# Graph network kernel: the half-group sums of the last loop are accumulated in three DRAM tables in turn, in place of two

### What does this kernel compute?

```python
h = jnp.maximum(_layernorm(x), 0.0)
x = x + _L0_gnn_ref(h, edge_index, W, a)        # att * h[src], summed by dst
h = jnp.maximum(_layernorm(x), 0.0)
# layer 1: row = src, col = dst
edge_input = jnp.concatenate([h[row], h[col], edge_attr], axis=-1)
messages = relu(edge_input @ W_weight + b_weight) * sigmoid(edge_input @ W_gate + b_gate)
x = x + jax.ops.segment_sum(messages, row, num_segments=12500)
```

### What was edited?

A third DRAM table, `later`, is made, and the sums of the halves go to x1, late and later in turn. The turn is fixed over 16 halves (8 groups): `table_of[h]` is h % 3, but for the last half, h = 15, which is 1 (by h % 3 it would be 0, and the next turn begins with 0). So the tables 0 and 2 take 5 of 16 halves, and table 1 takes 6. An add waits for the earlier add into its own table. SyncE zeroes `later` beside `late`. ScalarE may be V - 2 groups ahead in place of V - 1, since a table now comes round later. In the last addition ScalarE's queue loads a piece of `later` behind each of `late`, into buffers that are free by then (`sums_c`), and VectorE adds late and later first, then x1.

```diff
+        later = dram("later", [N + P, F])
...
+        table_of = [(h if h < 2 * V - 1 else 1) % 3 for h in range(2 * V)]
...
-        zeroed, added, sums_added = sem("zeroed"), sems("added", 2), sem("sums_added")
+        zeroed, added, sums_added = sem("zeroed"), sems("added", 3), sem("sums_added")
+        late_added = sem("late_added")
...
+        def sums_c(k):
+            at = (to_node, to_edge, msg, xt, t0, hot)[k % 6]
+            at = at[:].rearrange({3: "p a b -> p (a b)", 4: "p a b c -> p (a b c)"}[len(at.shape)])
+            return (at.bitcast(F32) if k % 6 == 5 else at)[:, 0:LC]
...
-                    sp.dma_start(late[bass.ds(i * ZERO, ZERO), :].rearrange("(p c) f -> p (c f)", c=2),
-                                 zeros[0:ZERO // 2, :]).then_inc(zeroed, 16)
+                    for table in (late, later):
+                        sp.dma_start(table[bass.ds(i * ZERO, ZERO), :].rearrange("(p c) f -> p (c f)", c=2),
+                                     zeros[0:ZERO // 2, :]).then_inc(zeroed, 16)
...
-            pool.wait_ge(zeroed, 16 * GU * passes)
+            pool.wait_ge(zeroed, 32 * GU * passes)
...
-            for a in range(2):
-                pool.dma_start(late[N + a * H:N + (a + 1) * H, :], zeros[0:H, 0:F]).then_inc(added[a], 16)
+            for k, empty in enumerate((late[N:N + H, :], late[N + H:N + P, :], later[N:N + P, :])):
+                pool.dma_start(empty, zeros[0:empty.shape[0], 0:F]).then_inc(added[k], 16)
...
                         for a in range(2):
-                            pool.wait_ge(added[a], 16 * q + 16)
+                            k = table_of[2 * s + a]
+                            pool.wait_ge(added[k], 16 * (table_of.count(k) * turn + table_of[:2 * s + a].count(k)) + 16)
                             pool.sem_inc(past_waits, 1)
-                            pool.dma_start((x1, late)[a][bass.ds(first[a], H), :], sums[s][a * H:(a + 1) * H, :],
-                                           accum_op=ALU.add).then_inc(added[a], 16)
+                            pool.dma_start((x1, late, later)[k][bass.ds(first[a], H), :], sums[s][a * H:(a + 1) * H, :],
+                                           accum_op=ALU.add).then_inc(added[k], 16)
                         pool.sem_inc(sums_added, 1)
-                for a in range(2):
-                    pool.wait_ge(added[a], 16 * (w * G + G) + 16)
+                for k in range(3):
+                    pool.wait_ge(added[k], 16 * table_of.count(k) * (w * GV + GV) + 16)
...
                 act.dma_start(sums_b(k), last_rows(late, k)).then_inc(both_in[k % 6], 16)
+                act.dma_start(sums_c(k), last_rows(later, k)).then_inc(both_in[k % 6], 16)
...
-            dve.sem_inc(sums_added, V - 1)
+            dve.sem_inc(sums_added, V - 2)
...
-                dve.wait_ge(both_in[k % 6], 32 * (k // 6 + 1))
+                dve.wait_ge(both_in[k % 6], 48 * (k // 6 + 1))
+                nc.vector.tensor_tensor(sums_b(k), sums_b(k), sums_c(k), ALU.add).then_inc(late_added, 1)
+                dve.wait_ge(late_added, k + 1)
                 nc.vector.tensor_tensor(sums_a(k), sums_a(k), sums_b(k), ALU.add).then_inc(both_added, 1)
```

### What does the profiler show before the change?

How to read it: one execution, slowest core, us unless ns; L and a number is a source line. 1 busy time by engine, 2 the same in 40 slices (tenths; PEclk the granted TensorE clock), 3 DMA queues, 4 the chain that set the end, 5 groups by cost and what they waited for, 6 DMA issues and landing times.

```text
span 5682.1 us, 128023 instructions
## 1 busy us (share of the span) xinstructions
PE 4160.4 (73%) x37279; PEld 3514.0 (62%) x37279; DVE 3335.4 (59%) x8023; ACT 1685.0 (30%) x3399; POOL 3658.9 (64%) x3929
## 2 busy tenths in 40 slices
PE   4777666666666666898888888888888678777773
PEld 3466665666666665487777777777777555555552
DVE  7998777777777777722222222222222189889884
ACT  2022222222222222433332233222332244444441
POOL 4677777777777776277777777777777723333332
PEclk8898888888888888999999999999999899999996
DMA  5233323333333323665555555555555588888886
GB/s 161 58 74 73 71 70 71 71 70 71 70 71 70 71 70 72 236 181 167 166 164 166 167 167 164 165 166 167 166 163 166 153 267 259 243 246 254 248 246 212
DMA packets 442962, 839.63 MB, mean 148 GB/s; under 512 B 121560, under 2 KB 262330, under 8 KB 442927
## 3 DMA queue, kind: packets, MB, share of 16 engines
q1 hardware_dynamic: 201263, 418.86, 25.3%
q0 software_dynamic: 179312, 386.22, 24.0%
q10 hardware_dynamic: 62352, 34.15, 2.0%
HBM read 538.87 MB, written 299.98 MB: 148 GB/s over the span
## 4 chain that ended last, share of the span: by engine, by line
POOL 45%; DMA 22%; issue 19%; PE 4%; DVE 4%; ACT 2%; POOLq 2%; ACTq 0%; SPq 0%; DVEq 0%
POOL parts L578 19%; POOL rows L560 13%; POOL gat L560 13%; DMA x<-xn 11%; DMA parts<-rows,sidx 6%; DMA late<-xn 3%; ACT rows L976 2%; PE ps L686 1%; PE ps L806 1%; PE ps L808 1%; DVE xn L1131 1%; DVE stats L1120 1%; DMA out_x<-rows 1%; POOLq L578 1%; PE ps L655 0%
## 5 line engine op out<-in xcount | busy, mean ns | idle before, releaser
L578 POOL DMA_INDIRECT parts<-rows,sidx x1664 | 1636.8, 984 | 519.1 <-issue 459.1
L730 PE MATMUL ps<-msg,to_node 128*128 128x128 f32 x3328 | 610.8, 360 | 685.3 <-DVE msg L1322 685.3
L806 PE MATMUL ps<-w_edge,gat 128*128 128x256 f32 x3328 | 1013.1, 387 | 2.0 <-DMA nodes_w<-table_b 2.0
L730 PEld LDWEIGHTS ps<-msg,to_node 128*128 128x128 f32 x3328 | 565.5, 265 | 707.1 <-issue 707.1
L808 PE MATMUL ps<-nodes_w,to_edge 128*128 128x256 f32 x3328 | 999.3, 382 | 0.0
L560 POOL DMA_INDIRECT gat<-table,sidx x832 | 791.2, 951 | 269.0 <-issue 256.0
L560 POOL DMA_INDIRECT rows<-table,sidx x832 | 791.7, 952 | 253.5 <-issue 253.2
L1410 DVE COPY rows<-srcf 128x8 f32 x208 | 41.5, 199 | 1516.1 <-DMA parts<-rows,sidx 1516.0
L976 ACT ACTIVATE rows<-ps 128x512 f32<-128x512 f32 x832 | 434.8, 603 | 1478.3 <-DMA parts<-rows,sidx 1397.8
L808 PEld LDWEIGHTS ps<-nodes_w,to_edge 128*128 128x128 f32 x3328 | 640.0, 192 | 87.1
L806 PEld LDWEIGHTS ps<-w_edge,gat 128*128 128x128 f32 x3328 | 623.1, 192 | 79.0 <-issue 2.1
(11 more groups left out here) (205 smaller groups left out, 6713.0 us busy)
## 6 DMA issues: line engine op xcount, KB each, us to landing
rows<-parts SPq DMA_DIRECT2D x208, 1028.0 KB, 5.7
ea<-in_edge_attr SPq DMA_DIRECT2D x422, 256.0 KB, 4.7
nodes_w<-table_b SPq DMA_DIRECT2D x208, 128.0 KB
parts<-rows,sidx POOLq DMA_INDIRECT x1664
nodes_w<-table_a SPq DMA_DIRECT2D x416, 64.0 KB, 4.0
gat<-table,sidx POOLq DMA_INDIRECT x832
rows<-table,sidx POOLq DMA_INDIRECT x832
x1w<-x ACTq DMA_DIRECT2D x208, 64.0 KB
```

The lines of the kernel that those rows point to most:

```text
L578: nc.gpsimd.indirect_dma_start(out=parts, out_offset=bass.IndirectOffsetOnAxis(ap=sidx[:, s, j:j + 1], axis=0), in_=rows[:, s, j, :], in_o ...
L730: mmi = pe.matmul(out_ps, to_node[:, s % 2, j * P:(j + 1) * P], msg[:, s % 2, j * F:(j + 1) * F], start=(j == 0), stop=(j == J - 1))
L806: pe.matmul(z, eat[:, s % 2, j // 4, (j % 4) * P:(j % 4 + 1) * P], w_edge[:], start=True, stop=False)
```

### How long did it take before?

| | us |
|---|---|
| median of 3 runs | 5677.19 (5672.79 to 5685.29) |
| the profiled execution | 5683.8 |
| its span, first to last instruction | 5682.1 |
| last loop, first to last compare (L1421) | 4563.5 to 5583.1 |
| last addition, first load to the end of the span | 5621.7 to 5682.1 |

### What was expected?

It took the adds' landings to hold the last loop at 4.93 us a step against VectorE's 4.40. Loop -103.2, drain -18.2 and last addition +12 gave -109.4 us: 5568 us from a median of 5677.2, range 5552 to 5615.

### Faster or slower?

New time over old: 0.9869, so faster.

The changed kernel takes 5605.86 us (median of 4 runs, 5595.81 to 5608.06), the kernel before 5677.93 us (4 runs). The ratio is 0.9869, with a 95% interval of 0.9854 to 0.9884: 1.3% faster, clear of what a measurement can tell. It was forecast at 5568 us, in a range of 5552 to 5615; the sign was right, and the gain is 72 us of the 109 that the sum gave. The time lies outside the 5556 to 5585 that the prediction gave its favoured case A.

The account below looks back on a forecast made before the run.

Parts of the forecast that it names:

- case A: Last loop: VectorE sets the pace, steps of 4.38 to 4.50 us, total 5556 to 5585 us; chance 0.65.
- What bounds the kernel: Last loop: VectorE's own rate is 4.40 us a step, the adds' 4.93, with eight buffers for sums between.
- The loop: Last loop, 208 steps: three tables let VectorE set the pace at 4.42 us a step, -103.2 us.
- B: Last loop: landings or DMA engines become the bound, from 5.87 us per landing and issue; 5605 us; chance 0.23.
- tight places: Last loop, two per turn where table 1 is reused early: a wait of some 0.9 us each, absorbed by buffers.
- GpSimd's own issuing: GpSimd in the last loop: issuing needs 0.82 + 0.82 + 1.43 = 3.07 us a step, under 4.40.
- The drain: Last compare to first load of the last addition: 38.6 us falls to 20.4 without a backlog, -18.2 us.
- The last addition: Final stage, 60.4 us before: ten extra loads of `later`, 6.4 MB, partly fitting idle DMA time, cost +12 us.
- Costed at nothing: Zeroing `later` in the first loop (20 us if uncovered) and a third pad of zeros on GpSimd: both hidden.
- D: First loop: zeroing `later` is not hidden, up to 20 us on top of the forecast, 5588 us; chance 0.05.
- C: GpSimd's DMA queue: the three tables' adds go one after the other, nothing won, 5689 us, slower; chance 0.07.
- about three steps ahead: Last loop: the large load is issued about three steps ahead and lands in 6.0 us, so VectorE does not wait.

Follow-up runs that it names:

- strict turn: The changed kernel with adds going to its three tables in strict rotation, GpSimd's loop unrolled over 24 groups: 5573.17 us, ratio 0.9841 to the kernel before.
- r1_changed: The changed kernel run once more, nothing altered, on one chip with the kernel before (5659.21 us): 5596.74 us, ratio 0.9892.

### Why the prediction had the sign right and the gain 37 us too large

**What bounds the kernel: right.** Two rates, VectorE's 4.40 us and the adds' slower one, with the buffers between. With landings shortened by other means (half the rows, plain writes), or in even turn over three or four tables, every run came to compares over 911 to 915 us.

**The loop: the term mis-sized, and with it the pace-setter wrong,** -103.2 us forecast, -78.7 measured. That more tables relieve the adds is right. The step that failed is "at a cycle of 5.3 us table 1 needs 6 x 5.3 / 8 = 4.0 us a step", and what was concluded from it, "All are under 4.40, so VectorE sets the pace". The cycle was read with two tables, where never more than two adds were on their way. With three the cycle of table 1 is 6.3 us, that is 4.7 us a step, and the uneven turn is over the limit of 5.87 us that the prediction itself named as B's point. What came is the first half of B: landings, not full DMA engines, since VectorE waited for `rows` only 0.3 us between 4600 and 5520 us. The strict turn, with the same tables and landings of 5.4 us, runs at 4.40, so the uneven turn together with the longer landings is the cause, shown from both sides.

The prediction called the tight places harmless, 0.9 us each, "which the buffers take up". From the timeline, the gaps between adds into `late` are 6.2 us on average between 4600 and 5480 us, and 6.1 where they are two halves apart, 1.7 over the 4.40. An estimate from them: six gaps are 37.3 us a turn where VectorE needs 35.2, so GpSimd loses 2.1 us in each of 26 turns, 55 us; the credit of six groups takes up 6 x 4.40 = 26, and 29 us are left. Measured: the loop took 940.9 us, and 14.7 + 204 x 4.40 = 912.3 would be VectorE's pace throughout; that is 28.6 us. The same working for `r1_changed`, with a mean gap of 6.15 us, leaves 18 us, and 18.9 were measured.

The 3.07 us called "GpSimd's own issuing" are misread too: its 1.43 us are, in the earlier trace rows, a wait for a landing. With four tables, where no landing holds it up, the two issues take 0.82 and 1.00 us. Nothing hung on it.

**The drain:** -18.2 forecast, -6.4 measured, from the same cause: a backlog was left. Where none is left (four tables) it is 18.9 us, against the 20.4 worked out.

**The last addition:** +12 forecast, +8.5 measured, and 8.3 with the third table only read. More of the extra bytes went into the idle stretch than was counted: between 5560 and 5584 us it now moves 420 GB/s at a share of 1.02, where the earlier trace rows has 185 at 0.64. By the rate of its first stretch, 377 GB/s, 6.4 MB are 17 us, so half of it is hidden.

**Costed at nothing:** right; the first compare stood at 4562.0 us with the zeroing in.

**The rivals.** A, chance 0.65, did not come: steps of 4.55 us are outside its 4.38 to 4.50. B, 0.23, did, by its condition (issue and landing of table 1 over 5.87 us) and its sign (GpSimd's waits for landings beside steps over 4.5 us). That the time is also B's 5605 us is in part luck: B took 37 us back in the loop alone, where 24.5 came; the drain then gave 11.8 less than forecast, and the last addition cost 3.5 less. B's last sentence is off: the loop's own gain is gone at a step of 4.93 us, and 4.96 is where the whole gain would be gone. D is refuted by the third table that is only zeroed and read. C in its strict form is refuted by four tables. Its kernel of truth is what the loop's term lacked: with three tables in turn the adds land later, 5.1 to 5.8 us in place of 4.4, at the same DMA share of 0.95.

What stays open: why the landings grow with the tables, whether by their place in GpSimd's queue or by their reads and writes on the DMA engines. Plain writes with three tables would tell more and were not run.

### What carries over to other kernels?

A latency read where its requests come one pair at a time is too short for a version that keeps more of them on their way; before the sum is made with it, ask what it may grow to and how near the tightest user is to its limit. When work goes round over several places, the one used most often sets the pace: 6 of 16 instead of 5 1/3 cost 19 us side by side on one chip, and 28 between the first two profiles, of different sets of runs. Buffers between a fast and a slow engine need not make up for the whole lag, only for its sum until the loop ends.

### What did the runs show of the hardware that was not expected?

- An accumulating DMA from GpSimd costs the DMA engines about three times a plain write: 13.2% against 4.2% of their time for 32 KB tiles at about two per 4.4 to 4.5 us; GpSimd's own issue is 0.82 to 1.0 us with it (0.82 and 1.00 in the four-table run) and 0.53 us without.
- Its landing depends on what else moves. Medians of 4900 to 5400 us in the last loop: 3.7 us for one add per group, 3.9 to 4.2 with two tables and full loads, 4.6 to 5.5 with three, 5.1 to 5.9 with four; and 2.5 us behind the loop, where only GpSimd's adds are left.
- The large loads of 1028 KB took 5.8 us to land with two tables and 6.9 with four, and VectorE felt nothing of it at a DMA share of 0.96: the last load of the four-table run is issued at 5464.6 us, and its compare starts at 5473.7, two steps or 9.1 us later. The prediction's "about three steps ahead" is a step too many; the margin is smaller than it says.
- Two runs (one add per group, the strict turn) began their last loop some 12 us later than the others, though nothing in the loops ahead of it differs from the kernels that they were made from; the strict turn's second profile began at 4565.3 us. The cause stays open, and a difference of this size between single runs says nothing of a change.
